# A Fourier tower on Trainium2: the channel lift turned round on 32x32 tiles, its result added straight into the block-diagonal state

## The chip, the cores and the metric

The kernel runs on all 8 NeuronCores of one Trainium2 chip. The batch of 64 images is split, 8 images per core, and the cores do not talk to one another. The metric is device microseconds of the slowest core.

## The reference, cut to what matters

A Fourier tower of 4 layers makes 64x64 images, which then pass two blocks of attention and experts as 64 tokens of width 64. The change touches only the tower:

```python
h = conv1x1(h, p_w, p_b)                     # 3 -> 32 channels
for i in range(4):
    x1 = fourier_layer(h, fw[i])             # 12 + 12 x 12 modes kept, 32 -> 32 channels
    x1 = relu(conv1x1(x1, w1_w[i], w1_b[i]))
    x1 = conv1x1(x1, w2_w[i], w2_b[i])
    h = h + x1
h = conv1x1(relu(conv1x1(h, q1_w, q1_b)), q2_w, q2_b)
```

## The kernel before

The state h is kept only as its spectrum: 24 x 12 modes, 32 channels, 8 images, real and imaginary parts. The adding of x1 to h and the 1x1 convolution w2 are therefore done on spectra. The 12 modes in y are 3 groups (KYG, g) of 4 (J4, j); the 24 modes in x are 4 blocks (K4, k) of 6 (KXI). A layer l runs like this on TensorE (PE), which is written out by hand, as are all queues; every edge between engines is a semaphore:

1. `d_product` (L662), layers 1 to 3: the spectrum in x of what the last layer made, per g, into the PSUM banks LEFT[g]. ScalarE (ACT) copies groups 0 and 2 to SBUF (`d_spectrum`, L871), VectorE (DVE) group 1 (L984).
2. `lift` (L521): w2 times that spectrum. For each g and k one product with 96 columns of the spectrum (`KSLAB` = 16 image parts x 6 modes) as the stationary operand and a block-diagonal 128x128 weight (`w2_bd`) as the moving one. The result lies in RIGHT[g] with the 96 parts on the partitions. In layer 0 the spectrum is that of the input and of the grid, and the weight is `lift`. One more product adds the bias at mode 0 (L523).
3. DVE adds it to the state `s_spectrum` (`s_acc`, 96x512 per g; L991, in layer 0 a copy, L989).
4. `transposes` (L530): 4 per g, from 96 partitions to 128 = 4 k x 32 channels, into LEFT[g].
5. ACT (k = 0, 1; L877) and DVE (k = 2, 3; L997) copy 32x384 pieces into `s_block_diagonal` (`s_bd`), whose 64 columns per mode hold block k of the parts only on the partitions of block k; the rest was zeroed once by GpSimd (POOL).
6. `mix` (L548): for every mode one product of 64 columns of s_bd as stationary with the mode's weights (`mode_weights`) as moving operand. A group g has 3 steps x3 of 8 products; the results of the even modes go to partitions 0 to 63, those of the odd ones to 64 to 127. They go to the banks MIX[g]: RIGHT, LEFT, RIGHT. ACT and DVE copy them in turn (L880, L1004).
7. `to_channels` (L558) transposes, DVE combines (L1012), `w1_mix` (L570), `t_product` (L587), `u_product` (L611) and `g_product` (L627) go back to space, through the relu, and to the spectrum in y.

The banks: T, U and G are two PSUM banks each, LEFT = (T0, T1, U0), RIGHT = (U1, G0, G1).

Between these stand fills: `fill(n)` (in the loop over layers) issues n pieces of `q_product` (L649) of the layer before, 6 records of 512 columns each, 16 pieces per layer, which the head of the tower needs; in layer 0 it issues keep-warm products on zeros (L468) in their place. Before: 2 ahead of `d_product`, 2 + 2 among the transposes, 2 ahead of `w1_mix`, 4 ahead of `t_product`, 4 ahead of `u_product`. GpSimd makes the head's weights for the layer after next (`q_split`: q_full L350, q_h L353, q_l L355) once all 16 pieces are done, and behind that it splits g into halves (L360, L362).

## Time and profile before

| what | us |
|---|---|
| median of 3 runs | 278.92 (277.19 to 286.21) |
| the profiled execution | 278.05 |
| its span on the slowest core (core 4) | 276.2 |
| spans of the 8 cores | 273.1 to 276.2 |
| mean granted TensorE clock of the cores | 0.978 to 0.998 |

The span goes from the first to the last instruction of core 4; 1.85 us of the execution lie around it. In the profile PE is TensorE's products, PEld its weight loads, and an fp32 product is two records. In the rows below a time is in us from the span's start, and what stands in brackets is the idle time of the engine ahead of the row and what ended it. Durations of PE records overlap, so the pace of a series is read from its starts.

### The profile page before, as it was taken

To read this page: it belongs to the slowest core of one execution; us is meant where nothing else is said; L and a number is where in the kernel's file an instruction comes from. 1 tells how busy PE (TensorE), PEld (TensorE's weight loads), DVE (VectorE), ACT (ScalarE), POOL (GpSimd) and SP (SyncE) were. 2 spreads that over 40 slices of the span, in tenths; PEclk is the share of its full clock that TensorE was granted. 3 is DMA by queue.
4 is the path that set the end of the run, shared out by engine and by line. 5 is a ranking of instruction groups with operands and counts; after the bars stand their busy time and mean duration, and the time that the engine had idled before them with its cause. 6 is when DMAs were issued, how large, how long until landed. Compare 5 with 4: busy or idle time off the path is not lost.

```text
span 276.2 us, 7683 instructions; the slowest of 8 cores (273.1 to 276.2 us)
## 1 busy us (share of the span) xinstructions
PE 262.3 (95%) x3343; PEld 179.7 (65%) x3343; DVE 155.5 (56%) x358; ACT 116.2 (42%) x225; POOL 111.2 (40%) x95
## 2 busy tenths in 40 slices
PE   8899999999999998999999989999999978999892
PEld 4798655577987555879865559798544345565551
DVE  6264448747234568362428664533475577787784
ACT  2053357734233767242438752432455350451240
POOL 5000297699200999100029999930000023173213
PEclk9999899999999999999999999999999999899998
DMA  6999800000370000000700000000000000000000
GB/s 136 307 268 364 276 11 2 4 2 2 118 226 2 2 2 2 2 0 2 286 20 2 2 4 0 2 2 4 0 2 2 0 0 2 0 2 1 0 0 19
DMA packets 3366, 14.38 MB, mean 52 GB/s; under 512 B 905, under 2 KB 1094, under 8 KB 3206
## 3 DMA queue, kind: packets, MB, share of 16 engines
q1 hardware_dynamic: 3248, 13.81, 15.9%
q8 instruction: 26, 0.43, 0.6%
q10 hardware_dynamic: 86, 0.09, 0.2%
q14 instruction: 6, 0.05, 0.1%
HBM read 13.77 MB, written 0.13 MB: 50 GB/s over the span
## 4 chain that ended last, share of the span: by engine, by line
PE 74%; POOL 9%; DVE 8%; ACT 3%; DMA 3%; issue 2%; ACTq 0%; DVEq 0%; POOLq 0%
PE bank_q L649 16%; PE bank_g L548 5%; PE bank_u L548 4%; PE bank_u L611 4%; PE bank_q L468 4%; PE bank_q L611 3%; PE bank_t L587 3%; POOL q_l L355 3%; POOL q_full L350 3%; DMA pack_rows<-in_rows 3%; PE bank_t L548 3%; PE bank_g L521 3%; PE bank_t L662 2%; PE bank_g L627 2%; DVE r_l L1039 2%; PE bank_t L570 2%
## 5 line engine op out<-in xcount | busy, mean ns | idle before, releaser
L350 POOL TENSOR_TENSOR q_full<-pack_rest,q_w_spread 128x2048 f32<-128x2048 f32 x4 | 14.8, 3708 | 79.9 <-PE bank_q L649 51.6
L1039 DVE SCALAR_TENSOR_TENSOR r_l<-bank_u,r_h 128x512 f16<-128x512 f32 x32 | 20.6, 686 | 19.6 <-ACT r_h L905 19.4
L649 PE MATMUL bank_q<-r_h,q_h 64*128 64x512 f16 x128 | 28.7, 379 | 0.0
L649 PE MATMUL bank_q<-r_h,q_l 64*128 64x512 f16 x128 | 28.5, 376 | 0.0
L649 PE MATMUL bank_q<-r_l,q_h 64*128 64x512 f16 x128 | 28.5, 376 | 0.0
L418 POOL TENSOR_TENSOR s_block_diagonal<-s_block_diagonal,minus_half 128x2 f32<-128x2 f32 x8 | 5.5, 694 | 56.1 <-DVE s_block_diagonal L1087 56.1
L975 DVE TENSOR_TENSOR t_l<-bank_t,t_h 128x1024 f16<-128x1024 f32 x16 | 19.6, 1225 | 14.9 <-ACT t_h L862 13.5
L468 PE MATMUL bank_q<-zeros 128*128 128x512 f16 x79 | 24.2, 435 | 0.9 <-DVE zeros L964 0.9
L905 ACT ACTIVATE r_h<-bank_u 128x512 f16<-128x512 f32 x32 | 17.4, 595 | 14.5 <-PE bank_u L611 14.5
L862 ACT ACTIVATE t_h<-bank_t 128x1024 f16<-128x1024 f32 x16 | 16.5, 1031 | 11.1 <-PE bank_t L587 11.1
L627 PEld LDWEIGHTS bank_g<-pack_half,r_h 128*128 128x128 f16 x384 | 16.0, 96 | 7.4 <-issue 3.8
L627 PE MATMUL bank_g<-pack_half,r_l 128*128 128x48 f16 x192 | 17.9, 184 | 1.9 <-DVE r_l L1039 1.3
L627 PE MATMUL bank_g<-pack_half,r_h 128*128 128x48 f16 x384 | 19.2, 184 | 0.2
L362 POOL TENSOR_TENSOR gs_l<-mode_products,gs_h 128x384 f16<-128x384 f32 x18 | 18.0, 999 | 1.4
L1039 DVE SCALAR_TENSOR_TENSOR r_l<-bank_q,r_h 128x512 f16<-128x512 f32 x24 | 15.4, 684 | 4.1 <-ACT r_h L905 4.1
L627 PEld LDWEIGHTS bank_g<-pack_half,r_l 128*128 128x128 f16 x192 | 15.0, 96 | 2.8 <-DVE r_l L1039 2.8
L611 PE MATMUL bank_u<-t_h,pack_half 32*128 32x512 f16 x128 | 16.6, 377 | 0.0
L548 PE MATMUL bank_g<-mode_weights,s_block_diagonal 128*64 128x64 f32 x256 | 16.3, 278 | 0.3 <-issue 0.3
L355 POOL TENSOR_TENSOR q_l<-q_full,q_h 128x2048 f16<-128x2048 f32 x4 | 16.3, 4075 | 0.3
L548 PEld LDWEIGHTS bank_g<-mode_weights,s_block_diagonal 128*64 128x64 f32 x256 | 15.6, 208 | 0.4 <-issue 0.4
L905 ACT ACTIVATE r_h<-bank_q 128x512 f16<-128x512 f32 x24 | 13.1, 604 | 5.0 <-PE bank_q L611 5.0
L877 ACT ACTIVATE s_block_diagonal<-bank_t 32x384 f32<-32x384 f32 x16 | 7.9, 493 | 15.4 <-PE bank_t L530 15.2
(273 smaller groups left out, 614.5 us busy)
## 6 DMA issues: line engine op xcount, KB each, us to landing
mode_weights<-in_w_modes SPq DMA_DIRECT2D x12, 768.0 KB, 11.7
mode_weights<-in_split SPq DMA_DIRECT2D x1, 2024.0 KB, 10.1
pack_rest<-in_rest SPq DMA_DIRECT2D x1, 703.5 KB, 15.7
head_acc<-in_x_head SPq DMA_DIRECT2D x4, 128.0 KB, 12.6
pack_half<-in_half SPq DMA_DIRECT2D x1, 312.0 KB, 15.6
pack_token<-in_token SPq DMA_DIRECT2D x1, 298.0 KB, 19.6
pack_fwd<-in_fwd SPq DMA_DIRECT2D x1, 160.0 KB, 2.6
pack_first<-in_first SPq DMA_DIRECT2D x1, 134.0 KB, 2.8
```

The lines of the kernel that those rows point to most:

```text
L350: P.tensor_tensor(t.q_full[:], c["eye"][:, None, None, :].broadcast_to((128, OP, MID, Y32)), t.a_rep[:, :, l, :, None].broadcast_to((128, ...
L355: P.tensor_tensor(t.q[1][:, l % 2], t.q_full[:], t.q[0][:, l % 2], ALU.subtract).then_inc(q_rdy, 1)
L362: P.tensor_tensor(y_spectrum(t, 1, n), t.g_full[n % 2], y_spectrum(t, 0, n), ALU.subtract).then_inc(gp_low, 1)
L468: mm(bank, t.zeros[:].broadcast_to((128, 128)), t.zeros[:].broadcast_to((128, COLS)), start=True, stop=True)
L548: last = mm(o[:, :, j], t.s_bd[:, g, j, :, 2 * x3 + p], t.modes[l % 2][:, g, j, 2 * x3 + p], start=True, stop=True)
L611: last = mm(u_banks(l, n)[i], c["inv_y_" + b][own, 128 * k:128 * k + 128], t.t1[a][own, n // 2 % 2, k], start=(step == 0), stop=(step == 5))
L627: last = mm(o, t.r[a][:, n, i, 128 * q:128 * q + 128], c["fwd_y_" + b], start=(a == 0 and b == "h"), stop=(a == 1))
L649: last = mm(QB[h], t.q[b][half, l % 2, 2 * n + i].rearrange("p m y -> p (m y)"), t.r[a][half, n, i], start=(first and i == 0 and step == 0 ...
L862: A(t.t1[0][:, n % 2].rearrange("p k (b x) -> p k b x", x=S), T[:].rearrange("p (b k x) -> p k b x", k=2, x=S), cp).then_inc(t_high, 1)
L905: A(t.r[0][:, n, h], u_banks(l, n)[h], ACT.Relu).then_inc(r_high, 1)
L975: V.tensor_tensor(t.t1[1][:, n % 2].rearrange("p k (b x) -> p k b x", x=S), T[:].rearrange("p (b k x) -> p k b x", k=2, x=S), t.t1[0][:, n ...
L1039: V.scalar_tensor_tensor(t.r[1][:, n, h], u_banks(l, n)[h], 0.0, t.r[0][:, n, h], ALU.max, ALU.subtract).then_inc(r_low, 1)
```

## The change

The lift's operands change places: the weight is stationary, the spectrum moves. One product takes a 32x32 weight (`w2_r`, the 32x32 w2 repeated on the 4 groups of 32 partitions) and the 96 columns of block k of one mode j, and writes 32 channels x 96 parts to the partitions 32k to 32k + 31, where s_bd has them. There are 48 such products per layer (g, j, k) in place of 12, and one for the bias. j = 2a + b: b chooses the bank and alternates, a = 0 and a = 1 are two parts of 8 products; the parts stand in the order (g, a) = (0,0), (1,0), (0,1), (2,0), (1,1), (2,1). A second part waits until the first part of its group is done (`half_lifted`). Group 0 goes to banks G, 1 to U, 2 to T (LIFTED). In layer 0 the spectrum has all 128 partitions and the weight is 128x32.

DVE then adds to (layer 0: copies into) s_bd in place, 32x192 at a time: 8 instructions for a group, k outside, b inside, with one semaphore increment per k. s_bd is now the state. `s_spectrum`, the transposes, and the copies L877 and L997 are gone; ACT has nothing between `d_spectrum` and the mixed products. RIGHT becomes (G0, G1, U1). `mix` of group 0 waits for group 0's adds, its third x3 (bank U1) for group 1's, and group 1 for all of them, as it overwrites the banks T and U. Fills: 1 behind the lift in place of 4 (`LIFT_FILL`), 5 in place of 4 ahead of `t_product`, 6 in place of 4 ahead of `u_product`.

```diff
-WARM_START, WARM_FIRST, WARM_SECOND, WARM_FILL = 6, 1, 3, 1
+WARM_START, WARM_FIRST, WARM_SECOND, WARM_FILL, LIFT_FILL = 6, 1, 3, 1, 1
-REST = {"w2_bd": (128, 3 * 128), "w1_bd": (128, L * 64),
+REST = {"w2_r": (128, 3 * C), "w1_bd": (128, L * 64),
-    t.s_acc = sb("s_spectrum", [KSLAB, KYG, J4, K4, C])
-        LEFT, RIGHT = (T0, T1, U0), (U1, G0, G1)
+        LEFT, RIGHT, LIFTED = (T0, T1, U0), (G0, G1, U1), (G, U, T)
+        def lifted(g):
+            return LIFTED[g][:].rearrange("p (b n) -> p b n", b=2)[:, :, 0:2 * KSLAB].rearrange("p b (a n) -> p a b n", a=2)
...
-                def lift(l, g):
+                def lift_part(l, g, a):
                     if l == 0:
                         pe.wait_ge(e_sb, 1)
                         pe.wait_ge(ld_lift, 48)
                     else:
                         pe.wait_ge(d_sb[g], l)
+                        if g == 1:
+                            pe.wait_ge(d_sb[2], l)
+                    if a == 1:
+                        pe.wait_ge(half_lifted[g], 2 * (l + 1))
                     for k in range(K4):
-                        spectrum = t.d[:, 0] if l == 0 else t.d[:, g]
-                        w = c["lift"][:, 128 * g:128 * g + 128] if l == 0 else c["w2_bd"][:, 128 * (l - 1):128 * l]
-                        o = RIGHT[g][0:KSLAB].rearrange("p (j k i) -> p j k i", j=J4, k=K4)
-                        last = mm(o[:, :, k], spectrum[:, KSLAB * k:KSLAB * k + KSLAB], w, start=True, stop=not (k == 0 and g == 0))
...
+                        for b in range(2):
+                            j = 2 * a + b
+                            own = slice(C * j, C * j + C)
+                            if l == 0:
+                                w, spectrum = c["lift"][:, 128 * g + C * j:128 * g + C * j + C], t.d[:, 0, KSLAB * k:KSLAB * k + KSLAB]
+                            else:
+                                w, spectrum = c["w2_r"][own, C * (l - 1):C * l], t.d[own, g, KSLAB * k:KSLAB * k + KSLAB]
+                            o = lifted(g)[C * k:C * k + C, a, b]
+                            last = mm(o, w, spectrum, start=True, stop=not first)
...
+                def lift(l):
+                    for g, a in ((0, 0), (1, 0), (0, 1), (2, 0), (1, 1), (2, 1)):
+                        lift_part(l, g, a)
...
                 def mix(l, g):
-                    pe.wait_ge(bd_act, 2 * (l * KYG + g + 1))
-                    pe.wait_ge(bd_dve, 2 * (l * KYG + g + 1))
+                    pe.wait_ge(s_add, K4 * (l * KYG + g + 1))
                     pe.wait_ge(ld_modes[l % 2][g], 16 * (l // 2 + 1))
+                    if g == 1:
+                        pe.wait_ge(s_add, K4 * (l + 1) * KYG)
                     for x3 in range(KX3):
+                        if g == 0 and x3 == 2:
+                            pe.wait_ge(s_add, K4 * (l * KYG + 2))
...
-                    for g in range(KYG):
-                        lift(l, g)
-                    transposes(l, 0)
-                    fill(2)
-                    transposes(l, 1)
-                    transposes(l, 2)
-                    fill(2)
+                    lift(l)
+                    fill(LIFT_FILL)
...
-                    fill(4)
+                    fill(5)
...
-                    fill(4)
+                    fill(6)
...
-                        for k in (2, 3):
-                            V.tensor_copy(placed(t, g, k), LEFT[g][C * k:C * k + C, 0:J4 * KSLAB].rearrange("p (j n x) -> p j n x", j=J4, x=KXI)).then_inc(bd_dve, 1)
+                        dve.wait_ge(w2_ps, 2 * (l * KYG + g + 1))
+                        for k in range(K4):
+                            for b in range(2):
+                                o, new = placed(t, g, k)[:, b::2], lifted(g)[C * k:C * k + C, :, b].rearrange("p a (n x) -> p a n x", x=KXI)
+                                if l == 0:
+                                    last = V.tensor_copy(o, new)
+                                else:
+                                    last = V.tensor_tensor(o, o, new, ALU.add)
+                            last.then_inc(s_add, 1)
```

How the queues stand, at three places of layer 1. On TensorE before, the lift (L521, L523), then transposes (L530) and the first q product of a fill (L649); in brackets the semaphores waited for:

```order
L521 MATMUL bank_u<-pack_rest,d_spectrum 96x4x32 [waits d_copied0]
L523 MATMUL bank_u<-pack_rows 96x32
L521 MATMUL bank_u<-pack_rest,d_spectrum 96x4x32 x3
L521 MATMUL bank_g<-pack_rest,d_spectrum 96x4x32 [waits d_copied1]
L521 MATMUL bank_g<-pack_rest,d_spectrum 96x4x32 x3
L521 MATMUL bank_g<-pack_rest,d_spectrum 96x4x32 [waits d_copied2]
L521 MATMUL bank_g<-pack_rest,d_spectrum 96x4x32 x3
L530 MATMUL bank_t<-pack_fwd,s_spectrum 128x96 [waits s_added]
L530 MATMUL bank_t<-pack_fwd,s_spectrum 128x96 x3
L649 MATMUL bank_q<-r_h,q_h 128x512 [waits r_low]
L649 MATMUL bank_q<-r_h,q_h 128x512
L649 MATMUL bank_q<-r_h,q_l 128x512 x2
```

And now the first parts of the lift, which is L536 (L539 is the bias):

```order
L536 MATMUL bank_g<-d_spectrum,pack_rest 32x96 [waits d_copied0]
L539 MATMUL bank_g<-pack_rows 32x96
L536 MATMUL bank_g<-d_spectrum,pack_rest 32x96 x7
L536 MATMUL bank_u<-d_spectrum,pack_rest 32x96 [waits d_copied2,d_copied1]
L536 MATMUL bank_u<-d_spectrum,pack_rest 32x96 x7
L536 MATMUL bank_g<-d_spectrum,pack_rest 32x96 [waits half_lifted0,d_copied0]
L536 MATMUL bank_g<-d_spectrum,pack_rest 32x96 x7
L536 MATMUL bank_t<-d_spectrum,pack_rest 32x96 [waits d_copied2]
L536 MATMUL bank_t<-d_spectrum,pack_rest 32x96 x7
L536 MATMUL bank_u<-d_spectrum,pack_rest 32x96 [waits half_lifted1,d_copied2,d_copied1]
L536 MATMUL bank_u<-d_spectrum,pack_rest 32x96 x7
L536 MATMUL bank_t<-d_spectrum,pack_rest 32x96 [waits half_lifted2,d_copied2]
```

The lift has moved ahead of everything else and has grown from 12 products to 48; group 1's first part stands between the halves of group 0, and it waits for the copy of group 2's spectrum too.

Behind it TensorE before had the last fill, and then mix (L548) of group 0 and the start of group 1:

```order
L649 MATMUL bank_q<-r_h,q_h 128x512 [waits r_low]
L649 MATMUL bank_q<-r_h,q_h 128x512
L649 MATMUL bank_q<-r_h,q_l 128x512 x2
L649 MATMUL bank_q<-r_l,q_h 128x512 x2
L649 MATMUL bank_q<-r_h,q_h 128x512 [waits r_low]
L649 MATMUL bank_q<-r_h,q_h 128x512
L649 MATMUL bank_q<-r_h,q_l 128x512 x2
L649 MATMUL bank_q<-r_l,q_h 128x512 x2
L548 MATMUL bank_u<-mode_weights,s_block_diagonal 64x2x32 [waits mode_weights1_0_loaded,s_placed_by_dve,s_placed_by_act]
L548 MATMUL bank_u<-mode_weights,s_block_diagonal 64x2x32 x7
L548 MATMUL bank_g<-mode_weights,s_block_diagonal 64x2x32 x16
L548 MATMUL bank_t<-mode_weights,s_block_diagonal 64x2x32 [waits s_placed_by_act,mode_weights1_1_loaded,s_placed_by_dve]
```

Now the end of the lift, one fill (L667) and mix (L566):

```order
L536 MATMUL bank_t<-d_spectrum,pack_rest 32x96 x7
L667 MATMUL bank_q<-r_h,q_h 128x512 [waits r_low]
L667 MATMUL bank_q<-r_h,q_h 128x512
L667 MATMUL bank_q<-r_h,q_l 128x512 x2
L667 MATMUL bank_q<-r_l,q_h 128x512 x2
L566 MATMUL bank_g<-mode_weights,s_block_diagonal 64x2x32 [waits mode_weights1_0_loaded,s_added]
L566 MATMUL bank_g<-mode_weights,s_block_diagonal 64x2x32 x15
L566 MATMUL bank_u<-mode_weights,s_block_diagonal 64x2x32 [waits s_added]
L566 MATMUL bank_u<-mode_weights,s_block_diagonal 64x2x32 x7
L566 MATMUL bank_t<-mode_weights,s_block_diagonal 64x2x32 [waits s_added,mode_weights1_1_loaded]
L566 MATMUL bank_t<-mode_weights,s_block_diagonal 64x2x32 x15
L566 MATMUL bank_u<-mode_weights,s_block_diagonal 64x2x32 x8
```

Three of four fills are gone from here, and mix has two waits for `s_added` more, ahead of bank_u and ahead of bank_t, where before it waited for the copies of each group alone.

On VectorE before, the copy of group 1's spectrum (L984), the adds (L991) and the copies into the block diagonal (L997):

```order
L984 TENSOR_SCALAR d_spectrum<-bank_t 128x384 [waits d_product]
L991 TENSOR_TENSOR s_spectrum<-s_spectrum,bank_u 96x512 [waits w2_product]
L991 TENSOR_TENSOR s_spectrum<-s_spectrum,bank_g 96x512 [waits w2_product] x2
L997 COPY s_block_diagonal<-bank_t 32x64x6 [waits s_transposed]
L997 COPY s_block_diagonal<-bank_t 32x64x6
L997 COPY s_block_diagonal<-bank_t 32x64x6 [waits s_transposed]
L997 COPY s_block_diagonal<-bank_t 32x64x6
L997 COPY s_block_diagonal<-bank_u 32x64x6 [waits s_transposed]
L997 COPY s_block_diagonal<-bank_u 32x64x6
L1004 COPY mode_products<-bank_g 128x256 [waits modes_mixed]
```

Now, with the adds into the block diagonal (L1002), up to the first copy of mixed products (L1010):

```order
L991 TENSOR_SCALAR d_spectrum<-bank_t 128x384 [waits d_product]
L1002 TENSOR_TENSOR s_block_diagonal<-s_block_diagonal,bank_g 32x2x16x6 [waits w2_product]
L1002 TENSOR_TENSOR s_block_diagonal<-s_block_diagonal,bank_g 32x2x16x6 x7
L1002 TENSOR_TENSOR s_block_diagonal<-s_block_diagonal,bank_u 32x2x16x6 [waits w2_product]
L1002 TENSOR_TENSOR s_block_diagonal<-s_block_diagonal,bank_u 32x2x16x6 x7
L1002 TENSOR_TENSOR s_block_diagonal<-s_block_diagonal,bank_t 32x2x16x6 [waits w2_product]
L1002 TENSOR_TENSOR s_block_diagonal<-s_block_diagonal,bank_t 32x2x16x6 x7
L1010 COPY mode_products<-bank_g 128x256 [waits modes_mixed]
L1010 COPY mode_products<-bank_t 128x256 [waits modes_mixed]
```

Nine instructions with six waits have become 24 with three waits.

## Rows read from the trace of the kernel before

**Rows 1.** The page: busy time of each engine, and the chain that ended last.

```profile
PE 262.3 (95%) x3343; PEld 179.7 (65%) x3343; DVE 155.5 (56%) x358; ACT 116.2 (42%) x225; POOL 111.2 (40%) x95
...
PE 74%; POOL 9%; DVE 8%; ACT 3%; DMA 3%; issue 2%; ACTq 0%; DVEq 0%; POOLq 0%
```

**Rows 2.** PE's timeline in layer 1: start, us, engine, line, operation, count.

```profile
61.88 0.42 PE L521 MATMUL bank_u<-pack_rest,d_spectrum 128*96 128x128 f32 x2
...
62.96 1.91 PE L521 MATMUL bank_g<-pack_rest,d_spectrum 128*96 128x128 f32 x16
64.71 0.49 PE L530 MATMUL bank_t<-pack_fwd,s_spectrum 96*128 96x96 f32 x4
65.14 0.39 PE L649 MATMUL bank_q<-r_h,q_h 64*128 64x512 f16 x2
...
68.74 1.14 PE L548 MATMUL bank_u<-mode_weights,s_block_diagonal 128*64 128x64 f32 x16
...
71.56 2.00 PE L548 MATMUL bank_t<-mode_weights,s_block_diagonal 128*64 128x64 f32 x32
```

**Rows 3.** Windows, layer 1: us, busy time of PE, PEld, DVE, ACT, POOL, then clock and DMA.

```profile
61.88:68.74 6.86, 6.86 (x66) 4.84 (x63) 4.73 (x8) 3.02 (x7) 6.78 (x4) 1.00 0.01 2
```

**Rows 4.** ACT's and DVE's timelines in the same stretch of layer 1.

```profile
62.08 0.49 ACT L871 ACTIVATE d_spectrum<-bank_u 128x384 f32<-128x384 f32 x1 [1.55 <-PE bank_u L662]
...
63.16 0.68 DVE L991 TENSOR_TENSOR s_spectrum<-s_spectrum,bank_u 96x512 f32<-96x512 f32 x1 [1.55 <-PE bank_u L521]
```

**Rows 5.** The chain in order of time, layer 1: start, us, what.

```profile
84.16 2.59 PE bank_q L649 x24
86.74 0.67 PE bank_t L587 x21
...
90.14 0.02 issue
...
90.27 3.72 POOL q_full L350
```

**Rows 6.** The chain in order of time, layer 0.

```profile
11.49 1.75 PE bank_g L521 x16
...
18.21 1.83 PE bank_t L548 x32
...
36.29 0.98 PE bank_q L468 x4
...
38.67 0.78 PE bank_t L587 x24
```

**Rows 7.** Line 491, 32x32 weights: its row in PE's timeline, and minimum, median, maximum duration.

```profile
26.30 0.41 PE L491 MATMUL bank_q<-pack_rest 32*32 32x4 f32 x8
...
L491 PE MATMUL bank_q<-pack_rest x8: 167/168/188, 26.3 to 26.5; 32*32 32x4 f32 x8
```

**Rows 8.** Groups by line on DVE: count, busy us, mean ns, idle before.

```profile
L997 DVE COPY s_block_diagonal<-bank_t 32x384 f32<-32x384 f32 x16 | 9.0, 560 | 1.4 <-PE bank_t L530 1.0
...
L1004 DVE COPY mode_products<-bank_g 128x256 f32<-128x256 f32 x8 | 3.4, 424 | 9.8 <-PE bank_g L548 9.8
L1012 DVE TENSOR_TENSOR y_spectrum<-y_spectrum,bank_u 128x192 f32<-128x192 f32 x8 | 2.5, 351 | 7.0 <-PE bank_u L558 7.0
```

**Rows 9.** DVE's timeline: four copies in layer 0, and two adds in layer 1.

```profile
13.99 2.34 DVE L997 COPY s_block_diagonal<-bank_t 32x384 f32<-32x384 f32 x4
...
78.41 0.62 DVE L1012 TENSOR_TENSOR y_spectrum<-y_spectrum,bank_u 128x192 f32<-128x192 f32 x2 [1.60 <-PE bank_u L558]
```

**Rows 10.** PE's timeline in layer 0.

```profile
10.24 0.43 PE L521 MATMUL bank_u<-pack_lift,d_spectrum 128*96 128x128 f32 x2 [0.84 <-DMA pack_rows<-in_rows]
...
18.02 2.02 PE L548 MATMUL bank_t<-mode_weights,s_block_diagonal 128*64 128x64 f32 x32
```

**Rows 11.** Windows, PE alone: us, busy time, granted clock, DMA share, GB/s.

```profile
32.00:36.00 4.00, 4.00 (x33) 0.57 0.42 162
...
54.00:58.00 4.00, 3.38 (x64) 1.00 0.00 0
```

More of the change, by code:

```diff
@@ L263, in build_program @@
         q_step, q_rdy = sem("q_full_step"), sem("q_split")
+        half_lifted = [sem(f"half_lifted{g}") for g in range(KYG)]
         d_ps, d_sb = sem("d_product"), [sem(f"d_copied{g}") for g in range(KYG)]
         w2_ps, s_add = sem("w2_product"), sem("s_added")
-        tr_ps, bd_act, bd_dve = sem("s_transposed"), sem("s_placed_by_act"), sem("s_placed_by_dve")
         mix_ps, p_act, p_dve = sem("modes_mixed"), sem("products_copied_by_act"), sem("products_copied_by_dve")
@@ L521, in lift @@
-                        last = mm(o[:, :, k], spectrum[:, KSLAB * k:KSLAB * k + KSLAB], w, start=True, stop=not (k == 0 and g == 0))
-                        if k == 0 and g == 0:
-                            last = mm(o[:, 0, 0], c["dc_s"], c["bias_rows"][:, C * l:C * l + C], start=False, stop=True)
-                    last.then_inc(w2_ps, 1)
-                def transposes(l, g):
-                    pe.wait_ge(s_add, l * KYG + g + 1)
-                    for j in range(J4):
-                        last = tr(LEFT[g][:, KSLAB * j:KSLAB * j + KSLAB], t.s_acc[:, g, j].rearrange("p k i -> p (k i)"), c["ident"][0:KSLAB, 0:KSLAB])
-                    last.then_inc(tr_ps, 1)
+                        for b in range(2):
[6 more added lines that the diff above has]
+                            o = lifted(g)[C * k:C * k + C, a, b]
+                            first = j == 0 and k == 0 and g == 0
+                            last = mm(o, w, spectrum, start=True, stop=not first)
+                            if first:
+                                used = 128 if l == 0 else 32
+                                mm(o, c["bias_rows"][0:used, C * l:C * l + C], c["dc_s"][0:used], start=False, stop=True)
+                            if a == 0 and k == K4 - 1:
+                                last.then_inc(half_lifted[g], 1)
+                            if a == 1 and k == K4 - 1:
+                                last.then_inc(w2_ps, 1)
@@ L871, in _ @@
                             A(t.d[:, g], LEFT[g][:, 0:SLAB], cp, scale=1 / (GS_SCALE * X_SCALE)).then_inc(d_sb[g], 1)
-                    else:
-                        act.wait_ge(bd_zeroed, 1)
-                    for g in range(KYG):
-                        act.wait_ge(tr_ps, l * KYG + g + 1)
-                        for k in (0, 1):
-                            A(placed(t, g, k), LEFT[g][C * k:C * k + C, 0:J4 * KSLAB].rearrange("p (j n x) -> p j n x", j=J4, x=KXI), cp).then_inc(bd_act, 1)
                     for n in range(0, GROUPS, 2):
@@ L984, in _ @@
                         V.tensor_scalar(t.d[:, 1], LEFT[1][:, 0:SLAB], 1 / (GS_SCALE * X_SCALE), None, ALU.mult).then_inc(d_sb[1], 1)
-                    for g in range(KYG):
-                        dve.wait_ge(w2_ps, l * KYG + g + 1)
-                        v = t.s_acc[:, g].rearrange("p j k i -> p (j k i)")
-                        if l == 0:
-                            V.tensor_copy(v, RIGHT[g][0:KSLAB, :]).then_inc(s_add, 1)
-                        else:
-                            V.tensor_tensor(v, v, RIGHT[g][0:KSLAB, :], ALU.add).then_inc(s_add, 1)
                     if l == 0:
@@ L1296, in weight_layout @@
     o = dft_constants() | token_layout(inp)
[L1297 removed]
+    w1_bd = np.zeros((J4, C, L, C, J2), np.float32)
     lift = np.zeros((3, KYG, J4, KYG, J4, C), np.float32)
     for j in range(J4):
[L1300 removed]
         w1_bd[j, :, :, :, j % J2] = w1.transpose(2, 0, 1)
@@ L1303, in weight_layout @@
             lift[:, g, j, g, j] = p_w.T
-    o["w2_bd"], o["w1_bd"], o["lift"] = w2_bd.reshape(128, -1), w1_bd.reshape(128, -1), lift.reshape(3 * KY, KYG * 128)
+    o["w2_r"] = np.tile(w2[:L - 1].transpose(2, 0, 1).reshape(C, -1), (J4, 1))
+    o["w1_bd"], o["lift"] = w1_bd.reshape(128, -1), lift.reshape(3 * KY, KYG * 128)
     o["bias_rows"] = np.concatenate([p_b.reshape(1, -1), b2[:L - 1].reshape(1, -1), b1.reshape(1, -1)], 1)
```

6 lines of the change are left out of this document (removed).

## The prediction

> **What bounds the kernel now.** I read the page first. TensorE is busy 95% of the span and no other engine passes 56%, and the chain that ended last lies 74% on PE [rows 1]. So TensorE's queue is the bound: whatever PE has to wait for, or has to do in addition, is paid. Then I read PE's timeline over the stage that the change rewrites, in layer 1 [rows 2]. The reader is to see rows that follow one another without a gap: lift from 61.88, transposes and two pairs of fills from 64.71, and the first mix at 68.74; bank_t, where mix of group 1 begins, at 71.56. Call 61.88 the layer's zero point; mix of group 1 begins 9.68 us behind it. In 61.88 to 68.74 the windows view has PE busy 6.86 of 6.86 us, while DVE is busy 4.73 and ACT 3.02 [rows 3]. The four fills are not idle padding in layers 1 to 3: they are q products that must be done anyway, and they hide the trips through VectorE and ScalarE [rows 2, 4]. The third view is the chain in order of time, further on in layer 1: when the last fill ends (90.14), GpSimd starts q_full (90.27), and behind it q_h, q_l and the splits of g [rows 5]. So GpSimd's chain hangs on the last fill, and PE's u products start there too. A delay that reaches the last fill moves both by the same amount, and nothing behind it absorbs it. Layer 3 has only the PE side.
>
> **What is removed.** Per layer: 12 lift products of 128 columns (with one bias product), 12 transposes, three 96x512 adds, six 32x384 copies on DVE and six on ACT. On PE the lift is 2.83 us (61.88 to 64.71). The lift and the transposes alone are 6.86 less four fills. One fill is 2.59/4 = 0.65 us [rows 5], so 6.86 - 2.6 = 4.3 us, of which some 0.2 is changing over between kinds of work.
>
> **What is added on PE.** 48 lift products per layer, each two records (fp32), so 96 records of 96 columns. The page has no 32x32 product of that length, so it is bounded. A 128-column record costs 1.75/16 = 109 ns start to start [rows 6]; 96 columns scaled are 82 ns. If nothing overlaps, the lift takes 96 x 0.082 = 7.9 us. The fastest fp32 records with 32x32 weights (4 columns) come at (0.41 - 0.17)/7 = 0.034 us [rows 7]; at that pace it takes 3.3 us. In layers 1 to 3 the order alternates two row groups (b) and the results go to two banks. Work that alternates two row groups overlaps in this trace: t products of 128 columns come at 0.78/24 = 33 ns, and q products of 512 columns at 2.59/24 = 108 ns [rows 5, 6], about half of what 512 columns at 2.4 GHz take (213). I take half of the serial cost for layers 1 to 3: **4.0 us**, 2.0 for the half that group 0 needs. In layer 0 the spectrum lies on all rows, so only output groups (column tiles) differ. Mix alternates two column tiles, and its 64-column records come at 1.83/32 = 57 ns [rows 6], just the serial pace of 109/2 plus 2. I see no overlap there and take **7.9 us** for layer 0.
>
> The Trainium skill, TensorE: Matmul & The Clock Gate, Part 3, has small-column tiles overlapping as row tiles do; for layer 0 that would give the 3.3 us bound, and it is a rival below. Mix does not decide it, since the page's weight load time (columns over 1.2 GHz, an estimate of 53 ns for 64) would also explain 57 ns.
>
> **What is added on DVE.** 24 instructions of 32x192 per layer instead of nine. An add of 192 elements takes 350 ns; for layer 0's copies, 384 elements take 560 and 256 take 424 [rows 8], which goes down to about 356 for 192. What counts is start to start. Two L1012 adds on the same partitions fit in 0.62 us, so the second starts 0.27 behind the first [rows 9]. The L997 copies, whose partitions change from 64 to 96 and back, do not overlap: (2.34 - 0.56)/3 = 0.59, duration plus 0.03 [rows 9]. The new code issues pairs (b) on one partition group and then goes to the next (k). A pair is 0.27 + 0.35 + 0.03 = 0.65 us, a group of eight 2.6, all 24 **7.8 us**. Bounds: pure streaming, 192 elements at the slope of these rows (1.06 ns each), 0.20 x 24 = 4.9; every one alone, 0.38 x 24 = 9.1.
>
> The Trainium skill, VectorE: DVE Perf Modes, section Two Vector instructions with no wait between them, says that an instruction starts only behind all earlier ones if its operands begin in another group of 32 partitions than the last ones. The trace agrees: 0.27 within, 0.59 across.
>
> **The new path, layers 1 to 3** (from the zero point). Group 0's second half is third of six lift parts, so its products are there at 2.0 + 0.2 (DVE started at 63.16, 0.2 behind the 62.96 at which PE went on to group 1 [rows 2, 4]) = 2.2. The (1,0) part waits for d_copied2, which ACT finishes at 62.08 + 0.49 = 62.57 [rows 4]; that is 0.7 behind zero, as the first part ends: nothing. DVE is done with group 0 at 4.8, group 1 at 7.4, group 2 at 10.0; the later products are always there first. PE: lift until 4.0, one fill until 4.7, mix of group 0 at 4.8, its third x at 7.4 instead of 6.6 (bank U1 still holds lifted data), and mix of group 1 at **10.0**, because it overwrites the banks of group 2: a wait of about 1.7 us with nothing to fill it. Before it was 9.7. So +0.3, and three of the four fills are still to be done: 3 x 0.65 = 1.95. They now stand at fill(5) and fill(6), in front of t and u products. There they hide nothing: the q products run into the t products (24 rows from 84.16, then bank_t at 86.74) and the u products directly [rows 5]. Each of these layers is **+2.25 us**, three are +6.8. Behind the adds on DVE are queued the copies of the products (L1004); mix of group 2 waits for them, but it comes 2.8 us later.
>
> **Layer 0.** Zero is 10.24, mix of group 1 started at 18.02, +7.8 [rows 10]. Now group 0's products come at 3.95 + 0.2 = 4.15, DVE is through with group 0 at 6.75, group 1 at 9.4, group 2 at 12.0; PE is through with the lift and a keep-warm at 8.2 and with mix of group 0 at 10.9, and then waits until 12.0: +4.2. Three keep-warm products move behind and cost 3 x 0.245 = 0.75 [rows 6]. Layer 0 is **+5.0 us**. The smaller pack_rest (96 columns less 384) changes nothing where PE waits.
>
> **Sum.** 5.0 + 6.8 = +11.8. Nothing is taken off: ACT loses six copies per layer, but DVE and PE are what is waited for. The profiled execution took 278.05 (span 276.2), so 289.9; the median of the runs shown is 278.92, 0.9 higher, which is less than my error. I say **290.0**. A measurement of this kernel can tell about 2% (5.6 us) from no change.
>
> The Trainium skill, TensorEngine Tiling (Array Packing), section PSUM Bottleneck, warns of this change: packing speeds up TensorE but not the emptying of PSUM, for which both ScalarE and VectorE should be used. Here the work moves to VectorE alone; if ACT took half of the adds, as an estimate, the 7.8 us would be about 4 and the lift PE-bound.
>
> **Rivals.**
> - *All 32x32 products pack*, column tiles too, 3.3 us per lift. For: the 0.034 us records. Against: mix at 57 ns. DVE still sets the end: 1.65 + 0.2 + 7.8 = 9.65, so 3 x 1.95 in layers 1 to 3, and 9.65 - 7.8 + 0.75 = 2.6 in layer 0: +8.4, **286.5**.
> - *No overlap on PE anywhere* (7.9 us in each layer). Mix of group 1 then at 4.15 + 7.8 = 12.0: +2.3 + 1.95 each, with layer 0 +17.7, **295.7**. Against: the halves of t and q products.
> - *DVE does not stop at a change of partitions.* Then 24 x 0.27 plus a tail of 0.1 are 6.6, mix of group 1 at 8.8: -0.9 + 1.95 = +1.05 in three layers. In layer 0 PE decides: 7.9 + 0.25 + 2.8 = 10.95, +3.9. Sum +7.0, **285.0**. Against: the L997 rows [rows 9].
> - *Not slower.* The place is the wait of mix of group 1 for all 24 adds. If DVE overlaps across partitions and the lift packs fully, it is at 1.65 + 0.2 + 6.6 = 8.45: +0.7 in three layers and +1.4 in layer 0, +3.5, **281.5**, within 2%. It decides from the point at which all 24 adds take under about 6.9 us. With both lower bounds (3.3 and 4.9) the adds are through at 6.75 and PE is at 3.3 + 0.65 + 2.8 = 6.75: -2.9 + 1.95 each, -0.3 in layer 0, 275. The change can hardly win more, since PE has as much to do as before (4.0 for 4.1).
> - *The granted clock falls in the new waits.* It stood at 0.57 of full over 32 to 36 us (near the 1.2 GHz level), though PE was busy all the while, and at 1.00 before and behind [rows 11]; that costs 0.43 x 4 = 1.7 us. Waits of 1.7 us could call that up in each layer: 290 + 4 x 1.7 = **297**. Against: 54 to 58 us has 0.6 us of idle and keeps 1.00 [rows 11].
>
> **How the numbers follow.** Forecast 0.52; full packing 0.13; no overlap 0.12; no stop 0.10; not slower 0.08; clock 0.05. Range: 282 to 296, from just above the not-slower case to the no-overlap case, leaving out about 0.15. Faster by over 2% (below 273.3) needs more than both lower bounds give: 0.03. Within 2%: 0.05 of not slower and 0.05 for half of the no-stop rival and 0.02 for errors elsewhere, 0.12. Slower 0.85.
>
> **What would show it.** Right: 24 DVE rows per layer of 0.35 us covering 7.8 us, PE idle some 1.7 us before bank_t of mix with DVE as releaser, a shorter one before the third x, the lift 4.0 us in layers 1 to 3 and 7.9 in layer 0, three fills more in front of t and u. Wrong: DVE covering its 24 in under 7 us; PE without a wait before bank_t; the last fill of layer 1 less than 6 us later than 90.14 (I expect 7.2); or time found behind 219 us, where the change does nothing.

## The result, and the profile after

The changed kernel takes 286.5 us (median of 4 runs, 285.82 to 287.73) where the kernel before, on the same chip, takes 282.35. In some runs of either kernel a core or more shows a lower granted clock and the time is some per cent longer, so every ratio here compares only the runs without that. The ratio of the two is then 1.0309, with a 95% interval of 1.0221 to 1.0397, and 1.0293 (1.0253 to 1.0334) when both were run again. The changed kernel is slower. A difference of 0.01 in the ratio is 2.8 us. The profiled execution took 285.93 us, 7.9 more than the one of before.

The page: busy time and the chain that ended last, as in [rows 1].

```profile
PE 257.8 (91%) x3583; PEld 173.9 (61%) x3583; DVE 163.7 (58%) x418; ACT 104.1 (37%) x201; POOL 111.2 (39%) x95
...
PE 66%; DVE 18%; POOL 9%; ACT 3%; issue 2%; DVEq 0%; ACTq 0%; POOLq 0%
```

TensorE does less (257.8 for 262.3 us), and yet the program is longer: PE has fallen from 74% to 66% of the chain and DVE has risen from 8% to 18%. The waits of PE name who did it: who waited, for whom, us in total, times, longest.

```profile
PE bank_t L566 <- DVE s_block_diagonal L1002: 4.5, 3, 1.5
PE bank_g L566 <- DVE s_block_diagonal L1002: 3.5, 3, 1.2
PE bank_u L566 <- DVE s_block_diagonal L1002: 1.7, 3, 0.6
PE bank_t L566 <- DVE s_block_diagonal L1000: 1.5, 1, 1.5
PE bank_g L566 <- DVE s_block_diagonal L1000: 1.4, 1, 1.4
...
PE bank_u L566 <- DVE s_block_diagonal L1000: 0.6, 1, 0.6
```

Twelve waits, 13.2 us, all in front of mix: group 0, its third x, group 1, in each of four layers. PE's timeline in layer 1, beside [rows 2]:

```profile
63.39 0.40 PE L536 MATMUL bank_g<-d_spectrum,pack_rest 32*32 32x96 f32 x16
...
64.13 0.40 PE L536 MATMUL bank_u<-d_spectrum,pack_rest 32*32 32x96 f32 x16 [0.23 <-ACT d_spectrum L884]
...
65.13 0.40 PE L536 MATMUL bank_t<-d_spectrum,pack_rest 32*32 32x96 f32 x16
65.46 0.39 PE L667 MATMUL bank_q<-r_h,q_h 64*128 64x512 f16 x2
...
67.47 2.08 PE L566 MATMUL bank_g<-mode_weights,s_block_diagonal 128*64 128x64 f32 x32 [1.18 <-DVE s_block_diagonal L1002]
70.08 1.19 PE L566 MATMUL bank_u<-mode_weights,s_block_diagonal 128*64 128x64 f32 x16 [0.53 <-DVE s_block_diagonal L1002]
72.78 2.09 PE L566 MATMUL bank_t<-mode_weights,s_block_diagonal 128*64 128x64 f32 x32 [1.51 <-DVE s_block_diagonal L1002]
```

The zero point is 63.39. The lift is over at 65.46, after 2.07 us, and mix of group 1 begins at +9.39 (before: +9.68). Between them lies DVE without a pause, as its timeline shows (beside [rows 9]):

```profile
64.84 2.58 DVE L1002 TENSOR_TENSOR s_block_diagonal<-s_block_diagonal,bank_g 32x192 f32<-32x192 f32 x8 [1.80 <-PE bank_g L536]
67.44 2.58 DVE L1002 TENSOR_TENSOR s_block_diagonal<-s_block_diagonal,bank_u 32x192 f32<-32x192 f32 x8
70.05 2.58 DVE L1002 TENSOR_TENSOR s_block_diagonal<-s_block_diagonal,bank_t 32x192 f32<-32x192 f32 x8
```

From 64.84 to 72.63 are 7.8 us for 24 adds.

Layer 0, PE's timeline (beside [rows 10]). Here the products differ only in the output partitions they write (their column tiles), so only column tiles can overlap, and they do.

```profile
9.60 0.35 PE L536 MATMUL bank_g<-d_spectrum,pack_lift 128*32 128x96 f32 x2
...
10.56 0.56 PE L536 MATMUL bank_g<-d_spectrum,pack_lift 128*32 128x96 f32 x16
10.89 0.56 PE L536 MATMUL bank_t<-d_spectrum,pack_lift 128*32 128x96 f32 x15
...
12.16 0.39 PE L471 MATMUL bank_q<-zeros 128*128 128x512 f16 x1
...
19.27 2.09 PE L566 MATMUL bank_t<-mode_weights,s_block_diagonal 128*64 128x64 f32 x32 [1.53 <-DVE s_block_diagonal L1000]
```

A part of 16 records takes 0.33 us (10.56 to 10.89), 21 ns a record, a quarter of the 82 that a record alone was put at. The lift takes 2.56 us, and mix of group 1 begins at +9.67 where it was +7.78.

The chain further on in layer 1, beside [rows 5]: the last fill ends at 93.30, and q_full follows.

```profile
85.38 3.23 PE bank_q L667 x30
...
89.39 3.91 PE bank_q L667 x34
93.30 0.02 issue
...
93.43 3.72 POOL q_full L353
```

From the layer's zero that is 29.91, where before it was 90.14 - 61.88 = 28.26: +1.65, which is the mix 0.29 earlier and three fills (1.95 us) more behind it. From zero point to zero point (10.24, 61.88, 115.25, 168.55, and 218.67 at the last 24 q products before; 9.60, 63.39, 118.51, 173.70 and 225.62 now) the layers take +2.15, +1.75, +1.89 and +1.80. With a start that is 0.64 earlier and a head that is 0.95 longer this makes the 7.9.

Layer 0 needs a word, as its length differs from core to core. On some cores the granted clock is low for a stretch that begins near 33 us, on others not. Here are a slow and a quick core of the changed kernel, core 2 and core 4 (windows view of PE: us, busy time, clock, DMA share, GB/s):

```profile
33.10:36.40 3.30, 3.30 (x26) 0.50 0.00 0
33.10:36.40 3.30, 3.30 (x37) 1.00 0.12 50
```

The three cores with that stretch take 53.8 us for layer 0, the other five 52.2 to 52.4. In the kernel before only the slowest core has it and takes 51.6, the others 49.7 to 51.0. The two slowest cores both have it, so it cancels in the +2.15.

The longer head goes with a lower clock in its first 9 us on the slowest core; over the same stretch before it was 1.00.

```profile
226.00:235.00 9.00, 7.95 (x50) 0.81 0.00 0
```

Whether the change has a part in this was not settled. Seven of the eight cores show 0.81 to 0.87 there, and one of eight before; but in the profiles of two altered kernels below (wide instructions, lift issued twice) all eight show 1.00.

### The profile page after: what moved, and what is told of

The parts are those of the page before. It is cut to its first block, busy times and chain, and to the rows that moved or that the text cites. A ratio compares the mean times of both kernels' runs of the same rounds, so it can differ in the third digit from the quotient of the medians.

```text
span 284.1 us, 8197 instructions; the slowest of 8 cores (281.8 to 284.1 us)
## 1 busy us (share of the span) xinstructions
PE 257.8 (91%) x3583; PEld 173.9 (61%) x3583; DVE 163.7 (58%) x418; ACT 104.1 (37%) x201; POOL 111.2 (39%) x95
## 4 chain that ended last, share of the span: by engine, by line
PE 66%; DVE 18%; POOL 9%; ACT 3%; issue 2%; DVEq 0%; ACTq 0%; POOLq 0%
PE bank_q L667 14%; DVE s_block_diagonal L1002 8%; PE bank_q L471 6%; PE bank_u L629 4%; PE bank_q L629 3%; PE bank_t L566 3%; POOL q_l L358 3%; PE bank_t L605 3%; DVE s_block_diagonal L1000 3%; POOL q_full L353 3%; PE bank_u L566 3%; PE bank_g L566 3%; PE bank_t L680 2%; PE bank_g L645 2%; DVE r_l L1045 2%
## 5 line engine op out<-in xcount | busy, mean ns | idle before, releaser
L667 PE MATMUL bank_q<-r_h,q_h 64*128 64x512 f16 x128 | 30.2, 378 | 0.0
L667 PE MATMUL bank_q<-r_l,q_h 64*128 64x512 f16 x128 | 30.1, 376 | 0.0
L667 PE MATMUL bank_q<-r_h,q_l 64*128 64x512 f16 x128 | 30.1, 376 | 0.0
L471 PE MATMUL bank_q<-zeros 128*128 128x512 f16 x79 | 26.2, 468 | 0.9 <-DVE zeros L971 0.9
L566 PE MATMUL bank_g<-mode_weights,s_block_diagonal 128*64 128x64 f32 x256 | 16.4, 296 | 4.9 <-DVE s_block_diagonal L1002 3.5
L566 PEld LDWEIGHTS bank_g<-mode_weights,s_block_diagonal 128*64 128x64 f32 x256 | 15.5, 209 | 6.7 <-DVE s_block_diagonal L1002 5.0
L566 PE MATMUL bank_u<-mode_weights,s_block_diagonal 128*64 128x64 f32 x192 | 13.9, 308 | 2.2 <-DVE s_block_diagonal L1002 1.7
L471 PEld LDWEIGHTS bank_q<-zeros 128*128 128x128 f16 x79 | 8.5, 118 | 10.8 <-issue 6.4
```

The costliest lines, as they stand in the source:

```text
L471: mm(bank, t.zeros[:].broadcast_to((128, 128)), t.zeros[:].broadcast_to((128, COLS)), start=True, stop=True)
L566: last = mm(o[:, :, j], t.s_bd[:, g, j, :, 2 * x3 + p], t.modes[l % 2][:, g, j, 2 * x3 + p], start=True, stop=True)
L667: last = mm(QB[h], t.q[b][half, l % 2, 2 * n + i].rearrange("p m y -> p (m y)"), t.r[a][half, n, i], start=(first and i == 0 and step == 0 ...
```

## The experiments

The theory: the chain of 24 adds on DVE sets when mix of group 1 begins; it costs nothing on PE in layers 1 to 3, but three fills that would have lain inside it now stand behind. In layer 0 it costs what it is longer than the old path. Rivals: that the lift itself, the lower clock, or the number of DVE instructions is what costs. Results below are ratios to the kernel before, with their intervals; the changed kernel has 1.0293 to 1.0309.

**The changed kernel once more**, as the measure for the others. Nothing is altered.

> The changed kernel itself, beside the others on one chip, so that they can be set against it: about 1.03 of the kernel before, 287 us.

1.0293 (1.0253 to 1.0334).

**The fills put back.** Nothing else is altered.

```diff
-WARM_START, WARM_FIRST, WARM_SECOND, WARM_FILL, LIFT_FILL = 6, 1, 3, 1, 1
+WARM_START, WARM_FIRST, WARM_SECOND, WARM_FILL, LIFT_FILL = 6, 1, 3, 1, 4
-                    fill(5)
+                    fill(4)
-                    fill(6)
+                    fill(4)
```

> Only the fill counts are changed back: 4 behind the lift, 4 and 4 ahead of the t and u products (changed kernel: 1, 5, 6). Theory (VectorE's 24 adds, 7.8 us a layer, decide when mix of group 1 starts, and PE idles 1.2 + 0.5 + 1.5 us meanwhile): the three fills go into waits. Lift 2.1 and four fills 2.6 end 0.6 us behind group 0's adds, the other two waits stay, mix of group 1 starts at 9.4 behind zero as in the changed kernel, and three fills fewer stand behind it: -3 x 0.65 in each of layers 1 to 3 and -0.75 in layer 0, about -6.6 us, so about 280, level with the kernel before. Rival (PE's fall to half clock in the waits, or the packed lift, is what costs): nothing or under 2 us changes, since the products are the same.

1.0042 (1.0018 to 1.0067), 280.58 us: some 7 us of the loss are gone. Its waits of PE show where the fills went: in layers 1 to 3 the waits for group 0 and for its third x are not there any more, and the one for group 1 stands as it was.

```profile
PE bank_t L566 <- DVE s_block_diagonal L1002: 4.7, 3, 1.6
```

Mix of group 1 begins at +9.38 to +9.40 in layers 1 to 3, as in the changed kernel. Most of the loss was three pieces of work standing in the wrong place, and with them back the new path costs about as much as the old one.

**The order of DVE's instructions**: b outside, k inside, so that each of the 24 begins in another group of 32 partitions than the one ahead of it.

```diff
-                        for k in range(K4):
-                            for b in range(2):
+                        for b in range(2):
+                            for k in range(K4):
...
```

> VectorE's eight instructions of a group in another order: b outside and k inside, so that every one of them starts on another group of 32 partitions than the one before. Same instructions, same data, one increment per k as before. Theory (an instruction stops at a change of partitions and runs on within one): start to start is 0.38 for all 24 in place of 0.27 and 0.38 in turn, 9.1 us in place of 7.8 a layer, mix of group 1 later by 1.3 us in all four layers, +5.2 us. Rival (VectorE runs at one pace whatever the partitions, or its adds are not what PE waits for): within 1 us of the changed kernel.

1.0436 (1.0412 to 1.046), 3.5 to 4.0 us more than the changed kernel. DVE's timeline in layer 0:

```profile
12.18 2.98 DVE L1000 COPY s_block_diagonal<-bank_g 32x192 f32<-32x192 f32 x8 [6.22 <-PE bank_g L536]
15.20 2.98 DVE L1000 COPY s_block_diagonal<-bank_u 32x192 f32<-32x192 f32 x8
```

Eight take 3.02 start to start instead of 2.61: 0.38 each, duration plus 0.03, as the L997 copies did [rows 9]. So two instructions on one group of partitions do overlap. DVE takes 1.2 us more a layer, and mix of group 1 begins at +10.5 instead of +9.4 in layers 1 to 3. The 5.2 us that I expected were too many by over a us.

**Twelve wide instructions instead of 24** (32x384), by giving b the modes 2b and 2b + 1.

```diff
-                            j = 2 * a + b
+                            j = a + 2 * b
...
-                            for b in range(2):
...
+                            o, new = wide_placed(t, g, k), wide_lifted(g, k)
```

> VectorE's pairs joined: j = a + 2b in place of 2a + b, so that one instruction of 32x384 takes both banks of a block k; 12 instructions a layer in place of 24, everything else as in the changed kernel. Theory: 0.56 + 0.03 = 0.59 in place of 0.65 for a pair, 7.1 in place of 7.8 us a layer, mix of group 1 earlier by 0.7: -2.8 us over four layers. Rival (what counts on VectorE is the number of instructions, at about 0.33 each): 12 of them would take half, -3.9 a layer until PE decides.

1.0163 (1.0135 to 1.0191), 3.6 to 4.1 us less than the changed kernel. DVE's timeline, layer 1:

```profile
65.42 2.29 DVE L1005 TENSOR_TENSOR s_block_diagonal<-s_block_diagonal,bank_g 32x384 f32<-32x384 f32 x4 [1.80 <-PE bank_g L540]
67.74 2.30 DVE L1005 TENSOR_TENSOR s_block_diagonal<-s_block_diagonal,bank_u 32x384 f32<-32x384 f32 x4
```

Half as many instructions take 2.32 a group for 2.61. So elements, not instructions, make most of the 7.8 us. Mix of group 1 begins at +8.5 in layers 1 to 3, 0.85 earlier, where I had expected 0.7. Over four layers that is some 3.4 us. The gain is larger than this; at the head's start the clock reads 1.00 on all cores here, which goes the same way and is not DVE's.

**The lift issued twice**, each part two times over with the same result. If the lift's length were the cost, this would show it.

```diff
+                    for again in range(2):
                         for k in range(K4):
...
-                                if a == 0 and k == K4 - 1:
+                                if again and a == 0 and k == K4 - 1:
...
```

> Every part of the lift is issued twice in a row, the second time over the first with the same result. Theory: a part of 16 records takes 0.33 us in layer 0 and 0.2 to 0.37 in layers 1 to 3, and PE's own lift counts only as far as it holds back VectorE's first add, three parts into the lift: +1.0 us in layer 0 and +0.6 to 1.0 in each of layers 1 to 3, about +3.5 us. What comes behind the first add is covered by VectorE's 7.8 us. Rival (PE is the bound in this stage): +2.1 to 2.6 in each layer, +9.

1.042 (1.0363 to 1.0476), 3.1 to 3.6 us more than the changed kernel. The total came out, but not from the parts that I had named. DVE's timeline on the slowest core, two groups of layer 0 and the first of layer 1:

```profile
13.32 2.59 DVE L1001 COPY s_block_diagonal<-bank_g 32x192 f32<-32x192 f32 x8 [7.36 <-PE bank_g L537]
...
20.66 2.59 DVE L1001 COPY s_block_diagonal<-bank_t 32x192 f32<-32x192 f32 x8 [2.12 <-PE bank_t L537]
...
68.14 2.58 DVE L1003 TENSOR_TENSOR s_block_diagonal<-s_block_diagonal,bank_g 32x192 f32<-32x192 f32 x8 [2.17 <-PE bank_g L537]
```

In layer 1 (zero 66.33) DVE begins at +1.81, where it was +1.45, and mix of group 1 begins 0.37 later; so it does in layers 2 and 3. A doubled lift costs no more than that there, and the lift once over is a small term. In layer 0 (zero 10.62) DVE begins at +2.70 for +1.69, the 1.0 us that I expected. But then PE stands still in the middle of the lift. PE's timeline, and the DMA queue that loads instructions over just this stop (`--dma`, 14.98 to 19.68: packets, MB, share of 16 engines):

```profile
14.28 0.71 PE L537 MATMUL bank_t<-d_spectrum,pack_lift 128*32 128x96 f32 x18
...
19.68 0.88 PE L537 MATMUL bank_t<-d_spectrum,pack_lift 128*32 128x96 f32 x13 [4.70 <-issue]
```

```profile
q8 instruction: 1, 0.02, 3.8%
```

All eight cores have such a stop, of 1.8 to 4.7 us, at the same place of the lift. On each of them a packet of 16 KB of the kind "instruction" is under way in the stop or as it begins (15.17 to 18.01 here), and PE goes on 1.3 to 1.7 us after it has landed. So PE most likely waited for its own instructions; no run was made to test it. Mix of group 1 is at +10.9 to +13.2 in layer 0 (+13.2 on this core) where +10.7 would be without a stop. The other way go a clock of 1.00 at the head's start, 0.9 us, and on this core a clock of 1.00 near 33 us, 1.5 us. These have nothing to do with the lift, so that the total agrees with the forecast is partly luck.

**ACT takes half of layer 0's copies** (k = 0 and 1), DVE the rest.

```diff
+                            for k in (0, 1):
+                                for b in range(2):
+                                    last = A(placed(t, g, k)[:, b::2], lifted(g)[C * k:C * k + C, :, b].rearrange("p a (n x) -> p a n x", x=KXI), cp)
...
-                        for k in range(K4):
+                        for k in range(2 if l == 0 else 0, K4):
```

> Only in layer 0, ScalarE copies blocks k = 0, 1 of each group into the block diagonal and VectorE k = 2, 3 (12 instructions each in place of 24 on VectorE). Layers 1 to 3 as in the changed kernel. Theory: layer 0's copies take 3.9 us in place of 7.8; PE is then through with lift, keep-warm and mix of group 0 at about 1.7 + 1.3 + 2.8 = 5.8 behind zero, and mix of group 1 starts there in place of 9.7: -3.5 to -3.9 us. Rival (layer 0 is bound by what lands by DMA, or by PE's clock): under 1 us.

1.0206 (1.017 to 1.0243), 2.4 to 2.9 us less, a us short of what I expected. PE's timeline on core 0, the slowest, shows why: the lift.

```profile
11.85 0.88 PE L537 MATMUL bank_u<-d_spectrum,pack_lift 128*32 128x96 f32 x16
12.49 0.88 PE L537 MATMUL bank_g<-d_spectrum,pack_lift 128*32 128x96 f32 x16
...
18.21 2.00 PE L574 MATMUL bank_t<-mode_weights,s_block_diagonal 128*64 128x64 f32 x32
```

A part of the lift takes 0.64 us and not 0.33. Mix of group 1 stands at +7.3 behind the zero at 10.92, on PE's own account. Four cores are so (+6.9 to +7.3); the four with parts of 0.33 have it at +5.9, which is 3.8 earlier than the changed kernel's +9.67 and what I had worked out. The granted clock over the slow lift reads 0.50 to 0.56 on three of the four cores, but 1.00 on core 0, so the clock goes with the pace on three of them and not on the fourth. In the changed kernel run again two cores have the slow lift too, and mix of group 1 is at +10.3 and +9.9 there, for 9.67: DVE's 7.8 us hide most of it.

**The fills set into the waits**: three behind the lift, one ahead of the third x, two ahead of mix of group 1, and 3 and 3 later on.

```diff
+                    if g == 1:
+                        fill(2)
...
                         if g == 0 and x3 == 2:
+                            fill(1)
...
```

> The fills are put where PE waits for VectorE: 3 behind the lift, 1 ahead of mix's third x of group 0, 2 ahead of mix of group 1, then 3 and 3 ahead of the t and u products (changed kernel: 1, 0, 0, 5, 6). Theory: five fills more, 3.25 us, lie in the 3.2 us of waits and push mix of group 1 back by at most 0.3; -2.9 in each of layers 1 to 3, and -1.2 in layer 0, where they are keep-warm products: -10 us, about 276, under the kernel before. Three fills still cover the splits of y and t. Rival (the fills ahead of t and u covered something, or GpSimd's chain decides there): under half of that, with PE idle ahead of the t or u products.

This gave no ratio. The same kernel was run again:

> The kernel with its fills in the waits once more (3 behind the lift, 1 ahead of the third x, 2 ahead of mix of group 1, then 3 and 3), since its first run had only one undisturbed time, 275.7. Theory: 275 to 277, -10 us against the changed kernel and under the kernel before. Rival (the fills covered something where they stood): 281 or more.

0.9894 (0.9853 to 0.9934), about 275.3 us: 11 us less than the changed kernel and 3 less than the one before. In layers 1 to 3 no wait of mix for DVE is left; layer 0's are the only ones (its copies are L1002 in this kernel):

```profile
PE bank_t L568 <- DVE s_block_diagonal L1002: 1.0, 1, 1.0
PE bank_g L568 <- DVE s_block_diagonal L1002: 1.0, 1, 1.0
...
PE bank_u L568 <- DVE s_block_diagonal L1002: 0.3, 1, 0.3
```

**All three together**: fills in the waits, wide instructions, ACT in layer 0.

> Fills in the waits, VectorE's pairs joined, and in layer 0 ScalarE copies blocks k = 0, 1. Theory: against the kernel with fills in the waits, 0.7 us less in each of layers 1 to 3 and some 3 in layer 0, where 6 keep-warm products, the lift and mix of group 0 then decide (6.6 us): 5 us less, about 271, 3% under the kernel before. Rival (VectorE's chain is no longer what PE waits for once the fills lie in its waits): no less than the kernel with the fills alone, 276.

0.9824 (0.9786 to 0.9861), about 273.4 us, the best of all, but only 1.9 below the last one, where I had expected 5. The part expected in layers 1 to 3 did not come. PE's timeline in layer 1 (lift from 60.54):

```profile
64.35 0.38 PE L681 MATMUL bank_q<-r_l,q_h 64*128 64x512 f16 x2
64.66 2.04 PE L580 MATMUL bank_g<-mode_weights,s_block_diagonal 128*64 128x64 f32 x32
66.63 0.39 PE L681 MATMUL bank_q<-r_h,q_h 64*128 64x512 f16 x2
...
69.84 2.04 PE L580 MATMUL bank_t<-mode_weights,s_block_diagonal 128*64 128x64 f32 x32
```

There is no bracket in it: mix of group 1 begins at +9.30 (+9.4 in the kernel with the fills alone) because PE has been at work until then. With the fills inside, PE was the bound already, and a shorter DVE chain has nearly nothing to give. The gain is layer 0's, where mix of group 1 begins at +7.25 on this core (+7.2 to +7.3 on five cores, +8.6 to +8.7 on the other three, whose clock was low in the lift).

**Keep-warm products in layer 0's waits** (7 behind the lift, 2 and 6 inside mix), to see what the fallen clock costs.

```diff
-                    fill(LIFT_FILL)
+                    fill(7 if l == 0 else LIFT_FILL)
...
+                    if g == 1:
+                        fill(6 if l == 0 else 0)
...
                         if g == 0 and x3 == 2:
+                            fill(2 if l == 0 else 0)
```

> In layer 0 alone PE's waits for VectorE are filled with keep-warm products: 7 in place of 1 ahead of mix, 2 ahead of the third x, 6 ahead of mix of group 1 (0.215 us each at full clock, so the 1.4 + 0.6 + 1.5 us of waits are just covered). Nothing is taken from another place. Theory (the granted clock falls to half in those waits, but mix keeps its pace of 57 ns a record at either clock, so the fall costs nothing there): the clock stays at 1.00 in layer 0's mix and the time stays within 1 us of the changed kernel. Rival (the fall costs what it takes from every PE row behind it): some 2 us less.

1.0283 (1.0232 to 1.0335): no change. The clock stood at 1.00 over the mix of groups 1 and 2, and it took 5.6 us (20.72 to 26.33); in the changed kernel's layer 0 (19.27 to 25.00), at a mean clock of 0.70, it took 5.7.

**The mix with other weights**: 64 neighbouring columns as the stationary operand instead of 64 that lie 24 bytes apart. The mix then multiplies columns of other modes, so the result is not the tower's; all else is the same. The operand alone, before and after:

```diff
-t.s_bd[:, g, j, :, 2 * x3 + p]
+t.s_bd[:, g, j].rearrange("p n x -> p (n x)")[:, 64 * (2 * x3 + p):64 * (2 * x3 + p) + 64]
```

> What mix is bound by: its stationary operand is 64 neighbouring columns of the block diagonal in place of every sixth, so mix multiplies other modes' data; all else is the changed kernel. Theory A (the weight load reads 64 words 24 bytes apart, and that sets 57 ns a record): the pace falls towards 35 to 40 ns, the 27 ns that 64 columns stream plus 10, at full clock. Theory B (column tiles take turns, or a load of 64 columns takes what it takes wherever they lie): 57 ns stays, at either clock.

One run, 281.59 us (the kernel before beside it 279.91), and 54.2 to 54.5 us from zero to zero in layers 1 and 2, where the changed kernel has 55.1 to 55.3. Windows of its first and its third piece of mix in layer 1, and PE's timeline:

```profile
66.67:67.82 1.15, 1.15 (x32) 1.00 0.05 14
71.98:73.72 1.74, 1.74 (x33) 0.50 0.90 346
```

```profile
66.67 1.15 PE L566 MATMUL bank_g<-mode_weights,s_block_diagonal 128*64 128x64 f32 x32 [1.18 <-DVE s_block_diagonal L1002]
...
71.98 1.97 PE L566 MATMUL bank_t<-mode_weights,s_block_diagonal 128*64 128x64 f32 x32 [1.58 <-DVE s_block_diagonal L1002]
```

One record takes 0.22 us at clock 1.00 and 0.31 at 0.50, so the pace is (1.15 - 0.22)/31 = 30 ns a record at full clock and (1.97 - 0.31)/31 = 53 ns at half. With the columns apart, the changed kernel at half clock has (2.08 - 0.32)/31 = 57 (window of its first piece of mix, below), and the kernel before had 57 at full clock [rows 6].

```profile
67.47:69.50 2.03, 2.03 (x32) 0.50 0.03 8
```

So at full clock the 57 ns belong to weights that lie apart. At half clock most of them (53) would be there anyway, and the gaps add 4. The 30 ns are also about half of the 54 that 64 columns cost at the serial pace of 109 ns for 128 [rows 6]: with neighbouring columns the two column tiles of the mix overlap as well.

## Why the prediction was right or wrong

- **The sign and the mechanism of the loss were right**: mix of group 1 waits for all 24 adds, nothing fills the wait, and three q fills per layer come later. The run with the fills put back shows that the fills cost, and the runs with another order and with wide instructions that the adds set the wait. The time lies in the range that I gave, but it got there by a rival's numbers and not by the forecast's, as below.
- **The DVE term was right**: 7.8 us forecast from [rows 8] and [rows 9], 7.8 measured; so was the overlap of two instructions in a pair. The page that speaks for it (the Trainium skill, VectorE: DVE Perf Modes, Two Vector instructions with no wait between them) is borne out by the order of k and b: 0.38 a piece across groups of partitions.
- **The fills were right**: three of them, 1.95 us, +1.65 by the last fill of layer 1. I wrote that this fill would be 7.2 us later than 90.14, and that under 6 would speak against me. It is 3.2 later, short by what layers 0 and 1 lacked of 5.0 and 2.25 and by a start 0.64 earlier.
- **The step that failed is the size of the lift**: 7.9 us in layer 0 and 4.0 in layers 1 to 3, where 2.56 and 2.07 are measured. For layer 0 I had taken the 57 ns of mix as a sign that column tiles do not overlap. They do, four deep, and the mix is slow for another reason, as the run with neighbouring columns shows. In layers 1 to 3 I had allowed for half of the serial pace, and it is a quarter. DVE therefore starts at 1.69 and 1.45 instead of 4.15 and 2.2. In layer 0 mix of group 1 is at +9.67, not +12.0: +1.9 and not +4.2, and the whole layer is +2.15 for 5.0. Layers 1 to 3 are +1.8 each for 2.25. The sum of the layers is 7.6 and not 11.8, and 286.5 instead of 290.0. The rival "all 32x32 products pack" had this, with +9.65 for mix of group 1 (measured 9.67 in layer 0 and 9.39 in layer 1) and 286.5 us, though its lift of 3.3 us was too long as well; I gave it 0.13. A small wait that I had put at nothing is there too: in layers 1 to 3 PE stands 0.23 us in front of the lift's second part, for ACT's copy (`d_spectrum`, L884). What the Trainium skill says in TensorE: Matmul & The Clock Gate, Part 3 (small column tiles overlap as row tiles do) stands by the trace: 21 ns for 82.
- **The rival of the clock had the fact right and the price wrong.** The granted clock did fall in the new waits, to 0.50 (its 1.2 GHz level) over the mix. The price of the mix at it is about 0: its pace is the same 57 ns. The keep-warm run says the same of layer 0, and so does core 7 of the changed kernel, whose clock stayed at 1.00 there and whose layer 0 took the same 52.2 us. In layers 1 to 3 the earlier mix and the three fills make 1.66 of the 1.8, so at most 0.2 a layer is left for the clock. Where the pace of the work follows the clock a fall does cost what I took: the low stretch near 33 us costs 1.5 us.
- **PSUM Bottleneck** (the Trainium skill, TensorEngine Tiling (Array Packing)): use both ScalarE and VectorE. In layer 0, where ACT shared, it gave 2.4 to 2.9 us. In layers 1 to 3 no run had ACT share; there filling the wait did the same service, and a shorter DVE chain on top gave next to nothing.
- **Time behind 219 us**: 0.95 us of the 7.9, which I said would speak against me. It goes with a lower clock at the head's start; why it fell there was not settled.

## What to carry to other kernels

When an edit moves work from a queue with independent work in it to a chain on another engine, first ask where the independent work stands afterwards: here putting three fills per layer back was worth 7 us with not one instruction more or less, and setting more of them inside the waits was worth 11. Before taking the pace of one product as that of another, check that both are bound by the same thing; here a stationary operand with gaps between its columns hid both the overlap of column tiles and the clock. Once a wait is filled, shortening what was waited for gains nothing, so do not count both gains.
